# The third coordinate's squares on VectorE, and the layer-norm statistics behind the sums

## The diff under test

For batches 1 to 7 the third coordinate's four squares leave ScalarE. VectorE computes them in a new function `z_squares`: four differences into the place of the square, then two multiplications in place over the chunks of `sums`. It stands behind the eighth `relu_lo` of the body. The layer-norm statistics of batch n+2, which stood there, go behind the sums. The third coordinate of batch 0 keeps its place on ScalarE and VectorE. The loading of the next coordinates also waits for the differences on VectorE.

```diff
@@ -67,7 +67,7 @@
 
     ROW = [sum(SEQ - j * P for j in range(kt)) for kt in range(NT)]
     NS = ROW[-1] + SEQ - (NT - 1) * P
-    NS_OPS = NT * COORDS
+    NS_OPS = NT * (COORDS - 1)
     EARLY = (3, 2)
     W1_ON_POOL = NF - 2
     KEY_ORDER = [*range(1, NT), 0]
@@ -238,6 +238,8 @@
         squares_done = sem("squares_done")
         early_diff_done = sem("early_diff_done")
         early_squares_done = sem("early_squares_done")
+        z_diff_done = sem("z_diff_done")
+        z_squares_done = sem("z_squares_done")
         sum_xy_done = sem("sum_xy_done")
         sum_xyz_done = sem("sum_xyz_done")
         dist_done = sem("dist_done")
@@ -267,8 +269,7 @@
 
         def squares_before(i):
 
-
-            return i * NS_OPS - len(EARLY)
+            return i * NS_OPS + NT - len(EARLY)
 
         def tokens(dram, i):
 
@@ -302,6 +303,8 @@
 
             def load_coords(i):
 
+                if not (isinstance(i, int) and i == 1):
+                    sp.wait_ge(z_diff_done, i * NT - NT)
                 sp.wait_ge(coords_stored, i * 16)
                 sp.wait_ge(squares_done, squares_before(i))
                 flat = coords[i].rearrange("s c -> (s c)").rearrange("(a n) -> a n", a=1)
@@ -517,7 +520,7 @@
                 pt = mbank[0][0:PARTS * COORDS, 0:SEQ // 2].bitcast(BF16)
                 nc.scalar.activation(pos_t[:, :], pt, ACT.Copy).then_inc(pos_t_done, 1)
 
-            def squares(i, kt, coords=range(COORDS)):
+            def squares(i, kt, coords=range(COORDS - 1)):
 
                 spread_on_pe = isinstance(i, int) and i == 0
                 if kt == NT - 1 and 0 in coords:
@@ -593,7 +596,7 @@
             squares(0, 1, range(COORDS - 1))
             act.wait_ge(early_diff_done, len(EARLY))
             squares(0, 1, range(COORDS - 1, COORDS))
-            squares(0, 0)
+            squares(0, 0, range(COORDS))
             v_hi(0, 0)
             v_hi(0, 1)
             distance(0, 0)
@@ -754,12 +757,29 @@
                 nc.vector.tensor_tensor(square[:, c, row], diff, diff, ALU.mult)\
                     .then_inc(early_squares_done, 1)
 
+            def z_squares(i):
+
+                c = COORDS - 1
+                dve.wait_ge(coords_loaded, i * 16)
+                dve.wait_ge(pos_neg_done, i * 1 + 1)
+                dve.wait_ge(sum_xyz_done, i * 2)
+                for kt in reversed(range(NT)):
+                    nc.vector.tensor_scalar(square[:, c, ROW[kt]:ROW[kt] + SEQ - kt * P], coords_wide[:, kt * P:SEQ, c],
+                                            pos_neg[:, kt, c:c + 1], None, ALU.add).then_inc(z_diff_done, 1)
+                for h, (a, b) in enumerate(CHUNKS):
+                    dve.wait_ge(z_diff_done, i * NT - (1 if h == 0 else 0))
+                    nc.vector.tensor_tensor(square[:, c, a:b], square[:, c, a:b], square[:, c, a:b], ALU.mult)\
+                        .then_inc(z_squares_done, 1)
+
             def sums(i, h):
 
                 a, b = CHUNKS[h]
                 if isinstance(i, int) and i == 0:
                     dve.wait_ge(early_squares_done, len(EARLY))
-                dve.wait_ge(squares_done, squares_before(i + 1) - (COORDS if h == 0 else 0))
+                else:
+                    dve.wait_ge(z_squares_done, i * 2 - 1 + h)
+                own = COORDS if isinstance(i, int) and i == 0 else COORDS - 1
+                dve.wait_ge(squares_done, squares_before(i + 1) - (own if h == 0 else 0))
                 nc.vector.scalar_tensor_tensor(out=sum_xy[:, a:b], in0=square[:, 0, a:b], scalar=TINY,
                                                in1=square[:, 1, a:b], op0=ALU.max, op1=ALU.add)\
                     .then_inc(sum_xy_done, 1)
@@ -991,13 +1011,15 @@
 
                 for m in range(NF):
                     relu_lo(n, m)
+                if attention:
+                    z_squares(n + 1)
+                relu_lo(n, NF)
+                if attention:
+                    sums(n + 1, 0)
+                    sums(n + 1, 1)
                 if ahead:
                     ln1_stats(n + 2)
                     ln1_var(n + 2)
-                relu_lo(n, NF)
-                if attention:
-                    sums(n + 1, 0)
-                    sums(n + 1, 1)
                 relu_lo(n, NF + 1)
                 relu_lo(n, NF + 2)
                 if attention:
```

More of the change, by code:

```diff
@@ L993, in body @@
                     relu_lo(n, m)
-                if ahead:
-                    ln1_stats(n + 2)
-                    ln1_var(n + 2)
+                if attention:
+                    z_squares(n + 1)
                 relu_lo(n, NF)
@@ L1000, in body @@
                     sums(n + 1, 1)
+                if ahead:
+                    ln1_stats(n + 2)
+                    ln1_var(n + 2)
                 relu_lo(n, NF + 1)
```

## What the kernel has to compute

```python
xn = layernorm(x)
V = xn @ wv.T + bv
pos = xn @ w3d.T + b3d                              # (8, 512, 3)
sq = sum((pos[:, :, None, :] - pos[:, None, :, :]) ** 2, axis=-1)
attn = softmax(causal(-sqrt(sq) / 4))
x = x + (attn @ V) @ wo.T + bo
h = layernorm(x)
h = relu(s0 * [h, -h] @ sign(k0)) * 2               # 256 -> 1024
h = relu(s1 * h @ sign(k1)) * 2                     # 1024 -> 1024
out = x + s2 * h @ sign(k2)                         # 1024 -> 256
```

## Baseline

| | before |
|---|---|
| measured, median of 3 | 453.2 us |
| the profiled execution | 456.84 us, span 455.1 us |
| TensorE matmuls | 422.2 us busy, 93% |
| VectorE | 282.5 us busy, 62% |
| ScalarE | 217.2 us busy, 48% |
| GpSimd | 99.1 us busy, 22% |
| one body in the steady loop (157.6 to 208.3 us) | 50.7 us, TensorE busy 48.63 |
| the squares of later batches on ScalarE (L533) | 53.6 us, 84 instructions |

### Profiler output for the unedited kernel

How to read it: one execution, slowest core, us unless ns; L and a number is a source line. 1 busy time by engine, 2 the same in 40 slices (tenths; PEclk the granted TensorE clock), 3 DMA queues, 4 the chain that set the end, 5 groups by cost and what they waited for, 6 DMA issues and landing times.

```text
span 455.1 us, 7081 instructions
## 1 busy us (share of the span) xinstructions
PE 422.2 (93%) x2408; PEld 240.1 (53%) x2408; DVE 282.5 (62%) x664; ACT 217.2 (48%) x374; POOL 99.1 (22%) x120
## 2 busy tenths in 40 slices
PE   6677996999989999899989999899989999899997
PEld 3345542575435844476446844466435844475445
DVE  5799855676666574876667565676667554845122
ACT  2175479034951279134952279034962289114210
POOL 3668003310061001510061002410061002200000
PEclk9888999899989999999999999899999999999999
DMA  4703131113411041113411052112410040002001
GB/s 139 220 1 118 68 116 48 48 59 100 139 52 46 25 164 66 46 46 96 152 50 49 24 184 47 46 46 68 128 32 27 24 140 0 2 15 79 0 0 48
DMA packets 28257, 31.37 MB, mean 69 GB/s; under 512 B 9544, under 2 KB 24016, under 8 KB 28240
## 3 DMA queue, kind: packets, MB, share of 16 engines
q1 hardware_dynamic: 28080, 31.14, 21.7%
q10 hardware_dynamic: 160, 0.01, 0.0%
HBM read 22.68 MB, written 4.26 MB: 59 GB/s over the span
## 4 chain that ended last, share of the span: by engine, by line
PE 51%; ACT 19%; DMA 12%; DVE 10%; issue 6%; SPq 0%; POOL 0%; DVEq 0%; ACTq 0%
PE fbank L1129 26%; PE fbank L1153 10%; ACT square L533 9%; PE mbank L1102 6%; DMA coords_wide<-coords_dram 6%; DMA coords_dram<-pos 5%; DVE probs_lo L775 5%; PE mbank L1070 4%; ACT r L568 2%; ACT dist L539 2%; ACT probs L546 2%; ACT L539 2%; PE mbank L1113 2%; DMA wo_rows<-L_attn_wo_dram 1%; DVE v L712 1%
## 5 line engine op out<-in xcount | busy, mean ns | idle before, releaser
L1129 PE MATMUL fbank<-r,w 128*128 128x512 f16 x1024 | 227.8, 383 | 0.0
L1129 PEld LDWEIGHTS fbank<-r,w 128*128 128x128 f16 x1024 | 101.1, 99 | 120.4 <-issue 4.2
L825 DVE SCALAR_TENSOR_TENSOR r<-fbank,r 128x512 f16<-128x512 f32 x128 | 87.7, 689 | 102.0 <-ACT r L568 102.0
L568 ACT ACTIVATE r<-fbank 128x512 f16<-128x512 f32 x128 | 75.6, 593 | 157.0 <-PE fbank L1129 156.8
L1153 PE MATMUL fbank<-w,r 128*128 128x256 f16 x512 | 59.2, 273 | 0.0
L1129 PE MATMUL fbank<-h_t,w 128*128 128x512 f16 x256 | 56.6, 379 | 0.0
L533 ACT ACTIVATE square<-coords_wide,pos_neg 128x128 f32<-128x128 f32 (+3 forms) x84 | 53.6, 719 | 4.7 <-DMA coords_wide<-coords_dram 4.7
L1153 PEld LDWEIGHTS fbank<-w,r 128*128 128x128 f16 x512 | 50.0, 98 | 6.1 <-DVE r L825 0.2
L1102 PE MATMUL mbank<-v,probs_hi 128*128 128x257 f16 x160 | 29.2, 284 | 19.2 <-DVE probs_lo L775 18.7
L1129 PEld LDWEIGHTS fbank<-h_t,w 128*128 128x128 f16 x256 | 25.0, 98 | 28.5 <-DVE h_t L818 0.3
L399 POOL TENSOR_TENSOR norm<-ve,neg_half 128x4 f32<-128x4 f32 x8 | 8.1, 1011 | 140.9 <-DVE ve L672 140.9
(11 more groups left out here) (126 smaller groups left out, 354.8 us busy)
## 6 DMA issues: line engine op xcount, KB each, us to landing
coords_wide<-coords_dram SPq DMA_DIRECT2D x7, 768.0 KB, 4.4
x_keep<-L_attn_x_dram SPq DMA_DIRECT2D x8, 512.0 KB, 3.6
x_cur<-x_new SPq DMA_DIRECT2D x8, 512.0 KB, 3.0
out_dram<-y SPq DMA_DIRECT2D x15, 256.0 KB, 2.2
x_in<-L_attn_x_dram SPq DMA_DIRECT2D x7, 512.0 KB, 4.3
x_t<-L_attn_x_turned_dram SPq DMA_DIRECT2D x6, 512.0 KB, 3.4
norm_wide<-norms_dram SPq DMA_DIRECT2D x6, 512.0 KB, 4.0
k_bits<-L_ffn_k_dram SPq DMA_DIRECT2D x1, 1024.0 KB, 10.3
```

Of the source, the lines that this page charges most:

```text
L568: nc.scalar.activation(r[:, 0, use % NF, :], fbank[use % FBANKS][:, :], ACT.Relu)\
L825: nc.vector.scalar_tensor_tensor(out=r[:, 1, use % NF, :], in0=fbank[use % FBANKS][:, :], scalar=0.0, in1=r[:, 0, use % NF, :], op0=ALU.ma ...
L1129: last = nc.tensor.matmul(fbank[use % FBANKS][:, :], weights[:, k, m * P:(m + 1) * P], source[:, part, k, :], start=(k == 0 and part == 0) ...
```

## Expected

TensorE was taken to bound the loop but for attend's one wait per body; 1.9 of its 2.14 us go in seven bodies, 453.2 - 13.3 = 439.9 us. Predicted 440 us, between 437.5 and 445.5.

## Measured

The kernel now needs 3.8% less time.

The kernel after took 437.95 us (median of ten runs, 436.15 to 439.9), and the kernel before, run beside it, 455.84 us (451.97 to 461.55; the 453.2 us told at the start is the median of its first three runs). The ratio is 0.9623, with a 95% interval of 0.9585 to 0.9662, so 3.8% or about 17.2 us less; it is taken over fast runs alone, without the one of 461.55 us in which the kernel before was in a slower state. The profiled execution took 438.21 us, with a span of 436.3 us.

What follows compares the result with a forecast made beforehand.

Steps and rivals of the forecast that it cites:

- Which wait bounds the loop: TensorE's wait in attend for the low part of the probabilities, 10.7 us in five bodies, 2.14 us each.
- The sum on ScalarE: Four squares instead of six in each half, 0.3 and 1.63 us saved, so the root comes 1.9 us earlier.
- one small term too large: Emptying the second layer's first bank waits for TensorE, starting near 168.8 instead of 169.10 us, 0.3 us earlier.
- The room on VectorE: Differences and squares take 3.2 to 3.5 us; the sums end at 172.8 and 174.1, before ScalarE needs them.
- feared to be slow: VectorE's differences and in-place squares take twice as long, root about 1 us later per body, some 460 us; slower 0.03.
- the sum: 1.9 of the 2.14 us of attend's wait go in each of seven bodies, 13.3 us in all.
- the 15 us that the forecast held to be all there was: Attend's wait in all seven bodies with attention, about 15 us to be had and no more.

## Looking back

### Why the prediction was right, and what it left out

**The main cause.** ScalarE's work between the landing of the coordinates and the square root set when TensorE could begin the attention's product, and a third of the squares left it. The wait of that product fell from 10.7 us in five bodies to 1.6 us, and over all seven bodies by 13.8 us. With the third coordinate's work left out on both engines a body takes 48.90 us, exactly as after the change, so it is the relief of ScalarE that shortens it, and VectorE's new work costs nothing. With the statistics moved alone the kernel took 453.5 us beside 453.51 us for the kernel before, so their move brings nothing by itself.

**Which wait bounds the loop: right.** The forecast named one wait of TensorE, that of the attention's product for the low part of the probabilities, 2.14 us a body, and saw no other that would take its place. After the change 0.33 us of it are left.

**The sum on ScalarE: right, with one small term too large.** Four squares of the first half were put at 1.85 us and took 1.90; of the second half at 3.27 us and took 3.33. The forecast held that ScalarE would then wait for TensorE's first bank of the second layer, which it empties between the two halves, so that the first half brings only 0.3 us. That wait is in the chain of waits of the kernel after (start us, us, what): it comes to the square root from TensorE, and no longer from the landing of the coordinates.

```profile
150.31 10.37 PE fbank L1151 x48
160.68 0.02 issue
160.71 0.05 ACT r L571
160.75 0.45 issue
161.20 3.00 ACT square L536 x4
...
166.32 1.37 ACT dist L542 x2
```

ScalarE begins to empty that bank 3.66 us after the second layer's start instead of 3.83, so the first half brought 0.17 us. The root was forecast 1.9 us earlier and came 1.73 us earlier.

**The room on VectorE: right.** The second chunk's sums were forecast 8.8 us after the second layer's start and ended at 8.99 us. The differences, feared to be slow because they read every third element, took 1.48 us for 1,280 elements, the squares 1.56 us. Groups of the kernel after by shape (busy us, mean ns):

```profile
L787 DVE TENSOR_TENSOR sum_xyz<-sum_xy,square 128x512 f32<-128x512 f32 x8 | 5.5, 692 | 0.3
...
L771 DVE TENSOR_TENSOR square<-square 128x512 f32<-128x512 f32 x7 | 4.8, 690 | 0.0
```

The Trainium skill, "VectorE: DVE Perf Modes", section on the TRN2 errata of SBUF-source operations, gives an fp32 `tensor_tensor` addition of N elements as (N + 151)/0.96 ns, 691 ns at 512. The trace agrees, with 692 ns for the additions of 512 elements in the sums, and the squares of 512 took 690 ns.

That room exists only because the statistics moved. With them left ahead of the sums, the sums ended 10.2 us after the second layer's start, the seven waits came to 5.1 us instead of 2.9, and the kernel took 441.49 us, 2.2 us more than with VectorE's new work left out.

**What the sum left out: the first body's longer wait and the clock.** 13.3 us were forecast and 17.2 us measured, more than the 15 us that the forecast held to be all there was. The step that failed is that limit: it put all seven waits at the 2.14 us of five steady bodies, and took the rest of TensorE's time as given.

- The first body's wait was 4.10 us, not 2.14, and fell by 3.1 us, not 1.9. Its coordinates land later in the body, so TensorE's first bank does not hold ScalarE back there, and the first half of the squares brings its whole 0.85 us. About 0.7 us of the 3.1 is an earlier landing, 2.53 instead of 3.22 us after the second layer's start, and most of that is likely no work of the change: with the statistics moved alone the landing was at 2.57 us and the wait 3.43, and with the waits filled the landing was at 2.71 us. The six other waits fell by 1.8 us each, a little less than forecast. ScalarE's first square of the first body (start us, us), before and after:

```profile
61.92 2.76 ACT L533 ACTIVATE square<-coords_wide,pos_neg 128x128 f32<-128x128 f32 x6 [2.42 <-DMA coords_wide<-coords_dram]
```

```profile
61.14 1.91 ACT L536 ACTIVATE square<-coords_wide,pos_neg 128x128 f32<-128x128 f32 x4 [1.74 <-DMA coords_wide<-coords_dram]
```

- After three of the seven waits in the profiled execution, TensorE's granted clock stood at half, 1.2 GHz, for part of the next 4.6 to 5.8 us, about 5 us lost in all. With the waits filled by matmuls that nobody reads, the kernel before keeps the clock at 1.00 in all bodies of its trace and takes 450.34 us, 0.6% less (0.3 to 0.9). So about 3 us of the gain of a typical run is clock, won because the waits became short: the runs of the kernel after have a mean granted clock of 0.984 to 0.988, those of before that ran beside the filled one mostly 0.970 to 0.981. The page of before had shown it: its row of the granted clock has slices at 8 tenths in the loop, and the windows of two of four bodies read 0.97. The Trainium skill, "TensorE: Matmul & The Clock Gate", Part 1, says that a gate chooses between 1.2 and 2.4 GHz by how busy TensorE has lately been. The windows agree in that means go down to 0.63 right after a wait and stay at 1.00 once the wait is filled, though not every wait was followed by a fall.

Waits of 13.8 us, or about 13 without the earlier landing, and some 3 us of clock come to 16 to 17 us, near the 17.2 us of the comparison (15.4 to 18.9 by its interval). The terms come from different executions, so no closer match is to be had.

**Where it was luck.** The forecast time, 439.9 us, lies 2 us from the 437.95 measured, closer than the two gains, because the kernel before ran slower beside the kernel after (455.84 us) than in the three runs from which the forecast started (453.2 us).

### What to carry to other kernels

When one engine's chain sets a wait of the bounding engine, move a part of that chain to an engine with slack, but place it by time and not by busy share: here VectorE had the room only after work that nobody was waiting for had gone behind the deadline, about 2 us of difference. Count the waits one by one over all bodies rather than from the steady ones. Short idle times of TensorE can cost more than their length when the granted clock falls behind them, here about 1.7 us more after a wait of 1.97 us, so read its windows right after each wait. The spread of the times can be a hint of it: 450.66 to 456.9 us in 17 runs of the kernel before, 449.89 to 453.03 us in ten with its waits filled.

### What was not expected of the hardware

In the trace of before the clock fell after three idle times of 1.97, 2.44 and 4.10 us, and not after the other four: the wait of 2.07 us at 184.76 us was followed by a window at 1.00, that of 1.97 us at 132.46 us by one at 0.63. What tells the two apart was not tried.

ScalarE is slower on the spread coordinates, which it reads at every third element, than elsewhere. Groups of the kernel after by shape (busy us, mean ns):

```profile
L536 ACT ACTIVATE square<-coords_wide,pos_neg 128x512 f32<-128x512 f32 x14 | 13.3, 1004 | 0.0
...
L536 ACT ACTIVATE square<-fbank,pos_neg 128x512 f32<-128x512 f32 x3 | 1.8, 688 | 0.0
```

```profile
L767 DVE TENSOR_SCALAR square<-coords_wide,pos_neg 128x512 f32<-128x512 f32 x7 | 4.0, 575 | 0.0
```

The same square of 512 differences takes 1,004 ns from the spread coordinates and 688 ns from the banks, where the elements lie in order, while VectorE's difference on the spread coordinates takes 575 ns. Whether it is the stride or the memory that makes ScalarE slow, no run here separates.
